# Last feed-forward tiles five steps apart, their way down in two halves, a fourth tile buffer, and the fourth batch's projections earlier

**Trace summary.** How to read it: one execution, slowest core, us unless ns; L and a number is a source line. 1 busy time by engine, 2 the same in 40 slices (tenths; PEclk the granted TensorE clock), 3 DMA queues, 4 the chain that set the end, 5 groups by cost and what they waited for, 6 DMA issues and landing times.

```text
span 709.8 us, 13252 instructions
## 1 busy us (share of the span) xinstructions
PE 667.4 (94%) x4828; PEld 311.3 (44%) x4828; DVE 444.8 (63%) x1247; ACT 548.9 (77%) x677; POOL 266.0 (37%) x526
## 2 busy tenths in 40 slices
PE   4899999999899999999999999999999999999993
PEld 2434222333345555555555555454555555532231
DVE  7885624566377685655567668677666566823756
ACT  4677898887777887888787877776777788889982
POOL 2128777677502624222121452462531227240000
PEclk9999999999999999999999999999999999999997
DMA  3359013165834324132241432325245323116100
GB/s 134 120 167 339 24 40 110 61 188 166 260 130 140 117 91 146 54 123 93 77 152 52 142 93 71 126 68 190 77 152 195 92 58 136 42 60 267 60 1 30
DMA packets 34703, 82.48 MB, mean 116 GB/s; under 512 B 5932, under 2 KB 11187, under 8 KB 34640
## 3 DMA queue, kind: packets, MB, share of 16 engines
q1 hardware_dynamic: 29520, 72.67, 31.0%
q0 software_dynamic: 4544, 8.44, 3.5%
q10 hardware_dynamic: 576, 0.53, 0.2%
HBM read 49.16 MB, written 33.36 MB: 116 GB/s over the span
## 4 chain that ended last, share of the span: by engine, by line
PE 67%; POOL 12%; DVE 6%; ACT 5%; issue 4%; DMA 3%; SPq 2%; DVEq 0%; POOLq 0%
PE ps L1433 24%; PE ps L1451 14%; PE ps L1422 13%; POOL expert_in L486 9%; PE ps L1395 8%; PE ps L1331 4%; ACT ex L627 4%; PE ps L1370 1%; SPq L336 1%; PE ps L1457 1%; PE ps L1408 1%; POOL rtmp_pool L271 1%; DMA qst<-parts 1%; DMA xs_s<-expert_in 1%; DMA expert_in<-xn_rows,slot 1%
## 5 line engine op out<-in xcount | busy, mean ns | idle before, releaser
L627 ACT ACTIVATE ex<-ps 128x1024 f32<-128x1024 f32 x512 | 494.1, 1022 | 134.6 <-PE ps L1422 130.9
L1433 PE MATMUL ps<-ex,vaug 128*9 128x512 f32 x2048 | 269.1, 597 | 1.6 <-DVE osb L1084 0.8
L1422 PE MATMUL ps<-qst,kst 32*128 32x512 f32 x1024 | 165.8, 499 | 11.0 <-ACT ex L627 7.9
L1422 PEld LDWEIGHTS ps<-qst,kst 32*128 32x128 f32 x1024 | 67.6, 182 | 239.3 <-ACT ex L627 231.2
L506 POOL DMA_INDIRECT expert_out<-ys_s,y_at x78 | 80.2, 1028 | 182.8 <-DVE ys_s L795 152.5
L1451 PE MATMUL ps<-xs_hi,w_hi 128*128 128x256 f32 (+1 forms) x234 | 77.0, 329 | 0.8 <-DVE hT L1102 0.8
L486 POOL DMA_INDIRECT expert_in<-xn_rows,slot x64 | 63.6, 994 | 19.7 <-issue 19.5
L1451 PE MATMUL ps<-xs_hi,w_lo 128*128 128x256 f32 (+1 forms) x234 | 65.7, 281 | 0.0
L1451 PE MATMUL ps<-xs_lo,w_hi 128*128 128x256 f32 (+1 forms) x234 | 65.6, 280 | 0.0
L1099 DVE SCALAR_TENSOR_TENSOR ga<-th,ps 128x256 f32<-128x256 f32 (+1 forms) x117 | 48.5, 414 | 24.7 <-ACT th L637 24.4
L1395 PE MATMUL ps<-w_ex,hT 128*128 128x128 f32 (+1 forms) x468 | 62.6, 283 | 0.0
(11 more groups left out here) (230 smaller groups left out, 604.5 us busy)
## 6 DMA issues: line engine op xcount, KB each, us to landing
w_ex<-wpack SPq DMA_DIRECT2D x39, 544.0 KB, 3.7
parts<-qkT SPq DMA_DIRECT2D x64, 256.0 KB
kst<-parts SPq DMA_DIRECT2D x12, 512.0 KB, 4.7
qst<-parts SPq DMA_DIRECT2D x12, 512.0 KB, 6.3
xs_s<-expert_in SPq DMA_DIRECT2D x39, 129.0 KB, 3.8
expert_in<-w_ex SPq DMA_DIRECT2D x9, 512.0 KB, 9.2
xn_rows<-expert_out SPq DMA_DIRECT2D x4, 512.0 KB, 6.5
v_all<-expert_out SPq DMA_DIRECT2D x4, 512.0 KB, 7.7
```

The lines of the kernel that those rows point to most:

```text
L627: A(ex[:, st % 2, 2 * hp:2 * hp + 2, :], ps[:, 2 * hp:2 * hp + 2, :], ACT.Exp, scale=DH ** -0.5, bias=SHIFT).then_inc(s["exp_done"], 1)
L1422: last = M(ps[:, h, :], kst[n % 2][rows, kb * P:(kb + 1) * P], qst[n % 2][rows, qh * QH:(qh + 1) * QH], start=True, stop=True)
L1433: last = M(bank(O_BANK)[32 * h:32 * h + VA, :], vaug[:, n // GB % 3, kb, at:at + VA], ex[:, st % 2, h, :], start=(kb == 0), stop=(kb == JT ...
```

**Timings so far.**

- time, median of 3 runs: 713.3 us (710.41 to 713.9)
- the profiled execution's own time: 711.57 us
- its span in the profile: 709.8 us
- granted TensorE clock, mean: 0.987
- TensorE busy (matmul): 667.4 us, 94%
- ScalarE busy: 548.9 us, 77%
- VectorE busy: 444.8 us, 63%
- GpSimd busy: 266.0 us, 37%
- chain that ended last: TensorE 67%, GpSimd 12%, VectorE 6%, ScalarE 5%

**Reference program.**

```python
xn = _layernorm(x)
x = x + attention(xn, Wq, Wk, Wv, Wo) + ffn(xn, w_router, w_gate, w_up, w_down)

# attention
v = _log_map(mu, x)
q = proj_h(v @ Wq.T); k = proj_h(v @ Wk.T); vv = heads(v @ Wv.T)
sc = (-q0 * k0 + einsum('bhqc,bhkc->bhqk', q[..., 1:], k[..., 1:])) / dh ** 0.5
out = einsum('bhqk,bhkc->bhqc', softmax(sc), vv)
return _project(_exp_map(mu, out @ Wo.T))

# ffn
topw, topi = top_k(softmax(x @ w_router.T), 2)
gate = silu(x @ w_gate[e].T); up = x @ w_up[e].T
out = sum over the two experts of topw * ((gate * up) @ w_down[e].T)
```

**Change tried.** The last seven tiles (k from 32 on) start later by 0 to 6 steps, so that they stand five steps apart; the last starts at step 224, where it was 218. The way down of the last eight tiles is cut into its two halves of 128 tokens, which stand in two successive steps and are copied out one by one. A tile's weights, rows and places have four buffers where they had three. The projections of the two halves of the fourth batch start at steps 96 and 110, where they were at 156 and 170. The background work of VectorE is taken from several chains in the order of their steps, and the sums of the expert outputs start at steps 240, 242, 245 and 247, where they started at 238, 241, 244 and 247.

```diff
-TB = 3
+TB = 4
...
-X_AT = [FFN0 + 4 * k for k in range(FT)]
-Y_AT = [x + 9 for x in X_AT]
+
+WIDE = 32
+X_AT = [FFN0 + 4 * k + max(k - WIDE, 0) for k in range(FT)]
+DOWN = {k: [(x + 9, MID, "y", (k,))] for k, x in enumerate(X_AT[:WIDE - 1])}
+DOWN.update({k: [(X_AT[k] + 10, LATE, "y", (k, 0)), (X_AT[k] + 11, MID, "y", (k, 1))] for k in range(WIDE, FT - 1)})
+DOWN[WIDE - 1] = [(X_AT[WIDE - 1] + 9, LATE, "y", (WIDE - 1, 0)), (X_AT[WIDE - 1] + 10, MID, "y", (WIDE - 1, 1))]
+DOWN[FT - 1] = [(X_AT[-1] + 8, MID, "y", (FT - 1, 0)), (X_AT[-1] + 9, MID, "y", (FT - 1, 1))]
+
+Y_AT = [DOWN[k][-1][0] for k in range(FT)]
...
-QKV_AT = {2: 28, 3: 36, 4: 44, 5: 51, 6: 2 * BSTEPS + 28, 7: 2 * BSTEPS + 42}
+QKV_AT = {2: 28, 3: 36, 4: 44, 5: 51, 6: 96, 7: 110}
...
-    u += [(x, MID, "x", (k,)) for k, x in enumerate(X_AT)] + [(y, MID, "y", (k,)) for k, y in enumerate(Y_AT)]
+    u += [(x, MID, "x", (k,)) for k, x in enumerate(X_AT)] + [part for k in range(FT) for part in DOWN[k]]
...
                 if st == FFN0 - 4:
-                    load_tile(1)
-                    load_tile(2)
+                    for f in range(1, TB):
+                        load_tile(f)
                 if st in Y_AT and Y_AT.index(st) + TB < FT:
                     f = Y_AT.index(st)
-                    sp.wait_ge(s["lent_read"], PLACE["y", (f,)] + 1)
+                    sp.wait_ge(s["lent_read"], PLACE[DOWN[f][-1][2:]] + 1)
...
             def store(k):
                 pool.wait_ge(s["places"], k + 1)
-                pool.wait_ge(s["lent_read"], PLACE["y", (k,)] + 1)
+                pool.wait_ge(s["lent_read"], PLACE[DOWN[k][-1][2:]] + 1)
...
-                    V.tensor_copy(ys_s[k % YB][:].rearrange("p j d -> p (j d)"), src[:, 0:ST]
-                                  ).then_inc(s["lent_read"], 1)
+                    rows = range(SJ) if len(args) == 1 else args[1:]
+                    V.tensor_copy(ys_s[k % YB][:, rows[0]:rows[-1] + 1].rearrange("p j d -> p (j d)"),
+                                  src[:, 0:len(rows) * D]).then_inc(s["lent_read"], 1)
...
-
-                chains = [half_batch(hb) for hb in range(2, OWN + 1)]
+                yield from in_turn([half_batch(hb) for hb in range(2, OWN + 1)])
...
+            def in_turn(chains):
+
                 heads = [next(c) for c in chains]
                 while any(heads):
                     i = min((h, i) for i, h in enumerate(heads) if h)[1]
                     yield heads[i]
                     heads[i] = next(chains[i], None)
 
-            def half_batch(hb):
-                yield QKV_AT[hb] + 1, 0.9
-                scale_v(hb)
-                for at in projection(hb):
-                    yield at, 1.2
-
-            def background():
-
-
+            def own_times():
                 yield QKV_AT[OWN] + 18
                 times(OWN)
-                for b in range(B - 1):
-                    first, at = exp_map(b), BSTEPS * (b + 1)
-                    for slice_at in first:
-                        if slice_at > at + 28:
-                            break
-                        yield slice_at
-                    if b == 1:
-                        yield QKV_AT[6] + 1
-                        scale_v(6)
-                        parts = projection(6)
-                        yield next(parts)
-                        times_at = next(parts)
-                    yield slice_at
-                    yield from first
-                    if b == 1:
-                        yield times_at
-                        next(parts, None)
-                        yield QKV_AT[7] + 1
-                        scale_v(7)
-                        yield from projection(7)
+
+            def later_half_batch(hb):
+                yield QKV_AT[hb] + 1
+                scale_v(hb)
+                yield from projection(hb)
+
+            def background():
+
+
+                yield from in_turn([own_times()] + [exp_map(b) for b in range(B - 1)]
+                                   + [later_half_batch(hb) for hb in range(OWN + 1, NHB)])
                 for b in range(B):
-                    yield (238, 241, 244, 247)[b]
+                    yield (240, 242, 245, 247)[b]
                     for _ in add_experts(b):
-                        yield (238, 241, 244, 247)[b]
+                        yield (240, 242, 245, 247)[b]
...
-                    for j in range(SJ):
+                    for at, j in enumerate(range(SJ) if len(args) == 1 else args[1:]):
                         for c, (i0, m) in enumerate(IC):
-                            last = M(dst[:, j * P:(j + 1) * P], hT[0:m, k % 2, c, j * P:(j + 1) * P],
+                            last = M(dst[:, at * P:(at + 1) * P], hT[0:m, k % 2, c, j * P:(j + 1) * P],
```

More of the change, by code:

```diff
@@ L53 @@
 TAIL = NSTEP
+MID, LATE = 0, 1
 FFN0 = 66
-X_AT = [FFN0 + 4 * k for k in range(FT)]
-Y_AT = [x + 9 for x in X_AT]
+WIDE = 32
[5 more added lines that the diff above has]
+Y_AT = [DOWN[k][-1][0] for k in range(FT)]
 GU_AT = {x + 2 + c: 3 * k + c for k, x in enumerate(X_AT) for c in range(3)}
-QKV_AT = {2: 28, 3: 36, 4: 44, 5: 51, 6: 2 * BSTEPS + 28, 7: 2 * BSTEPS + 42}
+QKV_AT = {2: 28, 3: 36, 4: 44, 5: 51, 6: 96, 7: 110}
 OWN = 5
@@ L73 @@
 LOG_AT = 28
-MID, LATE = 0, 1
 def psum_uses():
@@ L1179, in early, with half_batch @@
                 expert_weights()
-                chains = [half_batch(hb) for hb in range(2, OWN + 1)]
+                yield from in_turn([half_batch(hb) for hb in range(2, OWN + 1)])
+            def half_batch(hb):
+                yield QKV_AT[hb] + 1, 0.9
+                scale_v(hb)
+                for at in projection(hb):
+                    yield at, 1.2
+            def in_turn(chains):
                 heads = [next(c) for c in chains]
```

**Forecast.** It took TensorE to bound the kernel from step 66 and ScalarE after step 227. Late tiles 3.3 us, projections 1.5 us and the fourth buffer's some tenths made about 5 us saved: 708.5 us, range 704 to 713 us.

**Outcome.** Change in run time: +0.85%.

The kernel after takes 719.35 us, median of 4 runs (717.8 to 720.42), against 713.19 us of before (710.41 to 713.9): a ratio of 1.0085, 95% interval 1.0062 to 1.0107. The forecast was 708.5 us, between 704 and 713, and faster.

What follows compares the result with a forecast made beforehand.

Steps and rivals of the forecast that it cites:

- a gain of 3.3 us: Last tiles five steps apart: 3.8 us at best from six moved steps, counted as 3.3 us after some loss to unevenness.
- each of the six steps moved out of the ScalarE-bound tail: Last tile's x from step 218 to 224: each step costs TensorE 1.41 us where it cost ScalarE 2.04 us.
- The 1.41 us: TensorE's price of a bare attention step, from timeline starts: scores 0.44 us and weighing 0.97 us.
- the loads of the two engines (11.6 and 11.4 us) nearly even out: Late tile over five steps: TensorE about 11.6 us, ScalarE 11.4 us, nearly level, so some gain is lost to unevenness.
- the way down in halves makes this more even: Late tiles: halving the way down lessens the gain lost to unevenness, leaving 3.3 us of at most 3.8 us.
- the moved projections save 1.5 us of idle time: Fourth batch's projections, now steps 96 to 130: same TensorE work, saving 1.5 us of idle time around their old place.
- the fourth buffer is worth some tenths: Tile loads: a fourth buffer removes at most a late load, worth some tenths of a us.
- the expert outputs come in time: Sums at the end: outputs come six steps later, additions begin at step 240 instead of 238, still in time.
- The way to the other side: Outputs reach VectorE after step 240, its step 241 copy is late, projections stall earlier: about 717 us; chance of slower 0.09.

**Why the prediction was wrong.**

The main cause of the measured outcome is the layout of the last seven tiles, from which a gain of 3.3 us was expected. Five steps apart, with their way down in halves, they make steps 196 to 236 last 104.1 us in place of 100.5 us. With this part alone on the kernel before, the time rose by 4.1 us (ratio 1.0058, 1.0038 to 1.0079), with it alone taken back from the change, the kernel was no slower that could be measured (ratio 1.0011, 0.999 to 1.0031).

- **That each of the six steps moved out of the ScalarE-bound tail (the steps behind the last tile) costs TensorE only 1.41 us and saves 0.63 us.** This is the step that failed. In a step TensorE makes scores, ScalarE their exponentials, and TensorE weighs with them. The 1.41 us were the sum of the distances between TensorE's starts in one step, and the difference to the 2.04 us of ScalarE's two exponentials was taken for free time. A step with attention alone lasted 1.97 us there in the mean: ScalarE's instructions overlap a little, and 512 exponentials of 1.022 us kept it busy for 494.1 us. And only a part of the rest is free. With one unused matrix product, 0.62 us by the distances of starts, put into each of 20 such steps of the kernel before, they grew from 40.54 to 46.68 us, 0.31 us each. So about 0.3 us were free, half of what was counted on. TensorE's order within a step is fixed: first half of the scores, second half, the expert part, weighing. In the kernel before, the rest of its idle time in these steps lies between the halves of the scores (0.2 to 0.4 us at a time), while ScalarE still reads the bank of the second half, and nothing that stands behind in the order can use it. What stands behind is then in the way of the next scores, for which ScalarE waits.
- **That over a tile's five steps the loads of the two engines (11.6 and 11.4 us) nearly even out.** This failed too, and here the expected gain turned into a loss: a late tile took 12.9 us in its five steps (12.5 us by the medians), where a tile in four steps and one bare step had taken 12.28 us. With the same 20 products as two in every second step, the stretch took 49.99 us, 3.3 us more than spread evenly: the time left over in a light step does not serve the next. In the late tiles the two steps without gate products were meant to take the tile's transposes (x) and its way down. With the way down in halves, the step with x and the first half lasted 3.37 us in the mean. With it whole, the step behind x lasted 3.47 us, where the same way down cost 2.98 us four steps apart, behind a step that TensorE had filled. Steps 204 to 224 show the sum: one tile less, 382 matmuls in place of 414, and 53.35 us in place of 52.66.
- **That the way down in halves makes this more even.** It did not. Whole, in halves with x ahead, or in halves with x behind the weighing, steps 196 to 236 took 104.2, 104.1 and 105.0 us. In halves a new wait comes in: x and the first half use the same bank one after the other, so TensorE waits for VectorE, up to 1.77 us in one step where VectorE had slices of the exponential map ahead of it. But with that order turned round the wait moved to the second half, and the loss stayed.
- **That the moved projections save 1.5 us of idle time.** The idle time went along with them: TensorE was idle for 4.0 us in steps 156 to 196 before and for none after, and in steps 96 to 136 for none before and for 3.3 us after. The projections cost 14.0 us at their new place and gave back 13.7 us at the old one in the profile of the change; without the late tiles' part it was 12.5 and 13.6 us. The times cannot tell the gain from zero.
- **That the fourth buffer is worth some tenths.** This was not measured by itself. In four profiles with three buffers TensorE waited for the load of a tile in two, once each (0.8 us in the kernel before, 0.5 us in another), and in four profiles with four buffers not once. Steps 4 to 96 took 231.04 us in a profile with four buffers and 231.02 us in one with three.
- **That the expert outputs come in time.** They came later than before: VectorE stood 6.8 us for them ahead of its first sum, where in the kernel before it did not wait for them. That cost little, since from step 236 to the end it took 58.97 us in place of 58.66.
- **The way to the other side** was named as a late copy of the sums and stalls by the projections, 717 us. The time did come out on that side, and both were there, but they do not make up the loss. The late copy came at step 249 and not 241, and TensorE waited 0.9 us for it; with only the late tiles taken back it waited as long, and the kernel was no slower that could be measured. The projections' stalls at their new place (3.3 us) are no longer than those that went from the old (4.0 us).

The Trainium skill, page "Perfetto Trace Analysis", section "Optimization Strategy", says that where the most-contended engine changes over time, interleaving the regimes may improve the time. The trace does not bear it out here, and the measurement decides: mixing a ScalarE-bound step into each late tile left 20 steps at 53.35 us with a tile less in them.

The Trainium skill, page "Trainium Kernel Development and Optimization", section "Performance Expectations", calls matmul busy time a bad metric for the distance to the roofline, since matmuls are pipelined. The trace agrees: the view has TensorE busy for 51.03 of 53.40 us with four tiles and for 52.60 of 52.60 us with five.

What stays open: why the change as a whole (ratio 1.0085, 1.0062 to 1.0107) lies above the late tiles alone (1.0058, 1.0038 to 1.0079). The intervals overlap, and the two were measured at different times. The profile of the change has 1.5 us of a low granted clock in steps 104 to 108 that no other profile has; whether its other runs had it is not known. A late tile's work spread evenly over its five steps was not run, so it is not shown that five steps apart must lose.

**What to carry to other kernels.**

Two engines that hand each other work in every step did not share an average load here: a step lasted as long as its slower chain, and what a light step left over was gone at the head of the next. Before work is moved from a step bound by one engine into one bound by another, measure the free time by a dummy instruction at the very place where the work is to stand, and look at what stands behind it in the order. Where work has to go into such steps, spread it evenly: 20 products cost 6.1 us one to a step and 9.5 us as two in every second step.

**What was not expected of the hardware.**

The first steps differ with the run: to step 4 it took 38.89 us in the profile before and 41.14 us in that of a kernel with the same program until step 229. At the scores of step 1 the two were still 0.1 us apart. The rest goes with the granted clock, 0.70 and then 1.00 in the stretches of 5 us from 30 us on in the first, and in the other:

```profile
30.00:35.00 5.00, 4.98 (x18) 1.19 (x18) 4.39 (x20) 3.88 (x4) 0.84 (x2) 0.60 0.92 301
35.00:40.00 5.00, 5.00 (x34) 1.91 (x30) 2.80 (x6) 2.62 (x3) 3.67 (x8) 0.71 0.21 61
```

That is 2 us of a span, a third of the measured difference, and it has to be taken out before two single profiles are compared.

The same can happen in the middle of a run. In the profile of the change TensorE stood 1.54 us for VectorE near 300 us, the granted clock was 0.50 (1.2 GHz) from 302 to 304 us and back at 1.00 from 306 us on, and four steps took 1.5 us longer than in three other profiles. In these TensorE stood as long at the same place, and the clock stayed at 1.00.
